# A 3x3 convolution moved from row windows reloaded from DRAM to 32x32 tiles of TensorE that read resident tiles

## The chip, the cores and the metric

One Trainium2 chip, 8 cores, one image of the batch on each; the cores exchange nothing. The metric is the device time in microseconds (us) of the slowest core, inputs already in DRAM. Everything is float32.

## What is computed

The reference, cut to what matters (x is 8 x 32 x 512 x 512; `_gn` is a group norm over 16 groups of two channels with the statistics of the whole image):

```python
# layer 0: gate from 2x2 pooling, 1x1 convolution of 64 channels, 7x7 attention over channel max and mean
x = x + _L0_conv_ref(_gn(x), mlp_w, mlp_b, conv_w, conv_b, convout_w, convout_b)
# layer 1: 3x3 convolution, 32 channels to 32, zero padding of the normalised image, bias
x = x + _L1_conv_ref(_gn(x), L1_conv_weight, L1_conv_bias)
```

The result of layer 0 is called y below. The second group norm needs the mean and variance of all of y before its first output, so the 3x3 convolution can start only when all of y is there.

## The kernel before, in words

The image lies in 64 tiles of 8 rows. A tile is 128 partitions x 1024 columns: partition = strip (4 strips of two rows each) x 32 + channel, columns = the strip's two rows of 512. One tile is 512 KB, so the 64 tiles of y (32 MB) do not fit in the on-chip memory. Three stages follow one another, each engine with a program of its own, semaphores between them.

Stage 1 loads every tile once, last tile first (L254), and takes `bn_stats` of it on VectorE (L655); the 22 tiles loaded last (16 slots of a ring and 6 extra slots) stay for stage 2.

Stage 2 runs 64 steps, a tile a step, and a tail in which the tiles still in the pipeline are finished. Per step TensorE does the 1x1 convolution (L521, L539), eight transposes (L531), one more (L549) and the 7x7 attention as matrix products over windows (L562 to L566). The pooled rows of a tile go out to DRAM on ScalarE's queue (L242) and come back as windows ("taps") on SyncE's queue (`load_taps`, L266 and L267: four DMAs a tile). A tile's taps need the pooled rows of the next tile. GpSimd adds the result to x in place (L347), which makes y; ScalarE squares it for the second norm (L460). SyncE's queue also stores every y tile (`store_y`, L273), loads x tiles 22 to 63 (`load_x`) and the first three windows of stage 3 (`load_window`, L300), one after the other in the order of its loop; a wait there holds up all that stands behind it.

Stage 3 is the 3x3 convolution. y was stored in DRAM in a second layout, in which the two rows of every neighbouring pair alternate by channel, so that a window of four rows x 32 channels lies on 128 partitions. For each of 64 chunks of 8 output rows one window load of 1 MB (L300, ring of 3) brings the y rows, each twice since windows overlap. A matrix product (L600) has 128 rows of weights (4 input rows x 32 channels) and 64 columns (2 output rows x 32 channels); two of them, g = 0 and 1, write the lower and the upper 64 partitions of one PSUM bank. Three taps (dx) accumulate. The loop is 64 chunks x 2 banks x 3 taps x 2 = 768 products of 512 columns. ScalarE empties each bank with the bias (L475) and stores each chunk (L485, the last one L480). The centre weight holds the identity too, which adds y itself; `win` is 2 columns wider than the image and its border columns hold the mean, so that padding falls out.

A product of float32 shows as two matmul records and two weight-load records in the trace. TensorE's weight loads are the records of the engine called PEld.

Of the kernel before, what the change touches and what calls it, by code (L numbers as in the profile page):

```python
# [15 lines left out]
ALU = mybir.AluOpType  # L16
# [25 lines left out]
PAIRS = ROWS // 2  # L42
W3 = W + 2
ROW_PAIRS = H // 2

XRING = 16
EXTRA = 6
MRING = 10
IMRING = 4
WRING = 3  # L50
# [9 lines left out]
LEAD_X = 6  # L60
LEAD_WIN = 4
FIRST_LOAD = XRING + EXTRA
# [3 lines left out]
CHUNKS = list(range(1, TILES)) + [0]  # L66


def x_slot(n):

    return XRING + n if n < EXTRA else (n - EXTRA) % XRING


def x_turn(n):
    return 0 if n < EXTRA else (n - EXTRA) // XRING


def slot_uses(slot):
    return len([n for n in range(TILES) if x_slot(n) == slot])


def x_count(n):

    return 16 * (slot_uses(x_slot(n)) + x_turn(n))


def build(nc, x, mlp_w, mlp_b, conv_wt, conv_b, att_wt, att_b, c3_wt, c3_b,
          ident_c, group_c, group_win_c, chscale_c, icentre_c, out):
    with ExitStack() as ctx:
# [13 lines left out]

        y_d = nc.dram_tensor("y_scratch", ((ROW_PAIRS + 1) * C * 2, W), F32, kind="Internal").ap()

# [6 lines left out]
        ps_parx, ps_pary = ps[:, 7, 256:260], ps[:, 7, 260:264]  # L112
# [6 lines left out]
        def c3_bank(i, u):  # L119
            return ps[:, i % 2 * 2 + u, :]  # L120

# [3 lines left out]
        group_win = sb("group_win", [P, P])  # L125
        chscale = sb("chscale", [P, 1])
        icentre = sb("icentre", [P, 64])
# [4 lines left out]
        c3_w = sb("c3_w", [P, 3, 64])  # L132
        c3_s = sb("c3_s", [P, 3, 64])
        c3_f = sb("c3_f", [P, 64])
# [10 lines left out]
        slots = sb("slots", [P, XRING * N + WRING * PAIRS * W3])  # L145
        xt = slots[:, 0:(XRING + EXTRA) * N].rearrange("p (s n) -> p s n", n=N)
        mixed = sb("mixed", [P, MRING, N])
        win = slots[:, XRING * N:].rearrange("p (s a w) -> p s a w", a=PAIRS, w=W3)
# [4 lines left out]
        work = sb("work", [P, 3, N])  # L153
        prod = work[:, 0:2, :]
        ot = work[:, 0:WRING, :].rearrange("p s (u w) -> p s u w", u=2)
# [16 lines left out]
        x_in = sems("x_in", XRING + EXTRA)  # L172
# [10 lines left out]
        pad_rows = sem("pad_rows")  # L183
# [21 lines left out]
        y_out = sems("y_out", XRING + EXTRA)  # L205

        win_in = sems("win_in", WRING)
        c3_done = sems("c3_done", 2)
        out_done = sems("out_done", 2)
        o_out = sems("o_out", WRING)  # L210


        def y_tile(k):

            return bass.AP(y_d.tensor, (k * SUB * C * 2 + 1) * W, [[2 * W, P], [2 * C * W - W, 2], [1, W]])

        def y_windows(k):
            return bass.AP(y_d.tensor, k * PAIRS * C * 2 * W, [[W, P], [2 * C * W, PAIRS], [1, W]])

        def y_border(last):  # L220
            at = (ROW_PAIRS * C * 2 + 1) * W if last else 0
            return bass.AP(y_d.tensor, at, [[2 * W, C], [1, W]])
# [25 lines left out]
        def _(sp):  # L248

            for i, n in enumerate(reversed(range(TILES))):  # L250

                if i >= XRING and n >= EXTRA:
                    sp.wait_ge(bnx_done, i - XRING + 1)
                sp.dma_start(xt[:, x_slot(n), :], x[n]).then_inc(x_in[x_slot(n)], 16)  # L254
# [14 lines left out]
            def store_y(n):  # L269
                slot = x_slot(n)  # L270

                sp.wait_ge(y_done, n + 1)
                sp.dma_start(y_tile(n), xt[:, slot, :].rearrange("p (r w) -> p r w", r=2)).then_inc(y_out[slot], 16)  # L273

            def load_x(n):
                slot = x_slot(n)

                sp.wait_ge(y_out[slot], 16 * x_turn(n))
# [3 lines left out]
            def load_window(i):  # L282
                k, slot = CHUNKS[i], i % WRING


                if k:
                    for n in ([0, 1, 2] if i == 0 else [min(k + 1, TILES - 1)]):
                        sp.wait_ge(y_out[x_slot(n)], 16 * (x_turn(n) + 1))

                if k in (0, TILES - 1):  # L290
                    sp.wait_ge(pad_rows, 32)

                if i == 0:

                    for n in range(EXTRA):
                        sp.wait_ge(y_out[x_slot(n)], 16)
                    sp.wait_ge(sq_done, EXTRA)
                if i >= WRING:
                    sp.wait_ge(c3_done[1], i - WRING + 1)
                sp.dma_start(win[:, slot, :, 1:1 + W], y_windows(k)).then_inc(win_in[slot], 16)  # L300


            for step in range(TILES + LAG_STORE):
# [15 lines left out]
            for i in range(WRING, TILES):  # L319
                if i == WRING:  # L320

                    sp.wait_ge(y_ready, 1)
                    sp.dma_start(y_border(False), mrow[0:2 * C:2, :]).then_inc(pad_rows, 16)
                    sp.dma_start(y_border(True), mrow[0:2 * C:2, :]).then_inc(pad_rows, 16)
                load_window(i)
# [3 lines left out]
        def _(pool):  # L329
            def rows_sum(n):  # L330
                slot = x_slot(n)
# [7 lines left out]
            for step in range(STEPS):  # L339
# [4 lines left out]
                if 0 <= n < TILES:  # L344
                    slot = x_slot(n)
# [8 lines left out]
        def _(act):  # L354
            def root(which, par):
# [5 lines left out]
                (ident[:, :], ident_c), (group[:, :], group_c), (group_win[:, :], group_win_c),  # L361
                (chscale[:, :], chscale_c), (icentre[:, :], icentre_c),
# [5 lines left out]
            ]  # L368
            assert len(small_loads) == SMALL_LOADS
# [4 lines left out]
            act.wait_ge(zeros_set, 4)  # L374
# [17 lines left out]
            for r in range(2):  # L392
                for dy in range(3):
                    row = r + dy
                    at = row // 2 * 64 + row % 2
                    loads.append((c3_w[at:min(at + 64, P):2, :, r * C:(r + 1) * C],
                                  c3_wt[dy].rearrange("d c o -> c d o")))
# [16 lines left out]
            for step in range(STEPS + 1):  # L414
# [42 lines left out]
                if 0 <= n < TILES:  # L457

                    act.wait_ge(y_done, n + 1)
                    act.activation(mixed[:, n % MRING, :], xt[:, x_slot(n), :], ACT.Square, bias=px[:, 8:9],  # L460
                                   accum_out=ysq[:, n:n + 1]).then_inc(sq_done, 1)
# [5 lines left out]
            for i, k in enumerate(CHUNKS):  # L467
                slot = i % WRING

                if i >= WRING:  # L470
                    act.wait_ge(o_out[slot], 16 * (i // WRING))
                for u in range(2):

                    act.wait_ge(c3_done[u], i + 1)
                    act.activation(ot[:, slot, u, :], c3_bank(i, u), ACT.Identity, bias=py[:, 9:10])\  # L475
                        .then_inc(out_done[u], 1)

                    if i == TILES - 1:
                        act.wait_ge(out_done[u], i + 1)
# [352 lines left out]
```

## Time and profile before

| | us |
|---|---|
| median of 3 runs (984.15 to 989.84) | 989.13 |
| the profiled execution | 983.06 |
| its span, first to last instruction, slowest core (6) | 981.2 |
| spans of the other cores | 967.2 to 980.2 |
| stage 1 and first parameters, to the first product of stage 2 at full step | 0 to 129.8 |
| stage 2 with its tail | 129.8 to 641.8 |
| stage 3 | 641.8 to 981.2 |

The profile is of one execution, on its slowest core, and its times count from the first instruction. PE is TensorE's matmul record, PEld its weight load, DVE VectorE, ACT ScalarE, POOL GpSimd, SPq and ACTq the DMA-issuing instructions of SyncE and ScalarE. Busy time of PE counts overlapping matmuls once. PEclk is the share of full speed that TensorE's clock was granted.

### The profile page before, as it was taken

What the parts mean: (1) busy time and instruction counts of PE and PEld (TensorE: products, weight loads), DVE (VectorE), ACT (ScalarE), POOL (GpSimd) and SP (SyncE); (2) the same over time, 40 slices, a digit from 0 to 9 for tenths busy, and PEclk for the clock granted to TensorE, in tenths of its full rate; (3) what the DMA queues carried; (4) which work ended last, traced back from release to release, by engine and by line L of the source; (5) the groups of instructions that cost most, each with busy time, mean ns of one, the idle gap of its engine ahead of it and who ended that gap; (6) DMA issues with size and microseconds to landing.
All of it is one profiled execution on the core that took longest, in us unless ns stands there. A gap on an engine that the chain in (4) does not pass through costs nothing.

```text
span 981.2 us, 10134 instructions; the slowest of 8 cores (967.2 to 981.2 us)
## 1 busy us (share of the span) xinstructions
PE 824.6 (84%) x3308; PEld 323.5 (33%) x3308; DVE 503.5 (51%) x746; ACT 363.5 (37%) x519; POOL 230.2 (23%) x132
## 2 busy tenths in 40 slices
PE   0000078999999999999999995799999999999998
PEld 0000034444444444444444441233333333333333
DVE  5687779888888888898888972210000000000000
ACT  0000033455555555555555553422222222222222
POOL 0000022354454454454455443300000000000000
PEclk9999999999999999999999998999999999999999
DMA  8999802565889999999999989748999999999996
GB/s 272 320 342 335 287 4 84 162 191 167 218 247 260 253 247 245 257 255 248 274 240 274 256 225 255 253 146 279 293 287 309 305 303 303 306 304 312 301 299 243
DMA packets 110559, 249.30 MB, mean 254 GB/s; under 512 B 12628, under 2 KB 21204, under 8 KB 110508
## 3 DMA queue, kind: packets, MB, share of 16 engines
q1 hardware_dynamic: 85632, 206.20, 72.1%
q10 hardware_dynamic: 24876, 42.46, 11.6%
q8 instruction: 27, 0.44, 0.2%
q14 instruction: 24, 0.20, 0.1%
HBM read 172.88 MB, written 75.74 MB: 253 GB/s over the span
## 4 chain that ended last, share of the span: by engine, by line
PE 78%; DMA 15%; ACT 2%; DVE 1%; ACTq 1%; SPq 1%; issue 1%; POOLq 0%; POOL 0%; DVEq 0%
PE ps L600 32%; PE ps L521 12%; PE ps L539 11%; DMA slots<-x_dram 10%; PE ps L562 6%; PE ps L531 6%; PE ps L566 5%; PE ps L564 5%; DMA slots<-y_scratch 2%; DMA im_low<-pooled_scratch 2%; ACTq L406 1%; DMA pooled_scratch<-statT 1%; ACT mixed L423 1%; DVE bnx L655 1%; PE ps L549 1%
## 5 line engine op out<-in xcount | busy, mean ns | idle before, releaser
L600 PE MATMUL ps<-slots,c_s 128*64 128x512 f32 x1024 | 243.9, 596 | 0.0
L347 POOL TENSOR_TENSOR slots<-slots,mixed 128x1024 f32<-128x1024 f32 x64 | 150.8, 2357 | 242.6 <-DVE hmax L712 209.9
L475 ACT ACTIVATE work<-ps,py 128x512 f32<-128x512 f32 x128 | 88.0, 687 | 250.9 <-PE ps L600 250.9
L600 PE MATMUL ps<-slots,c_f 128*64 128x512 f32 x512 | 133.5, 597 | 2.9 <-DMA slots<-y_scratch 2.9
L521 PE MATMUL ps<-slots,mix_s 128*128 128x512 f32 x256 | 128.5, 625 | 8.5 <-ACT mixed L423 8.5
L600 PEld LDWEIGHTS ps<-slots,c_s 128*64 128x64 f32 x1024 | 76.2, 137 | 145.4 <-issue 145.4
L539 PE MATMUL ps<-work,mix_s 128*128 128x512 f32 x256 | 122.1, 600 | 0.9 <-DVE work L732 0.9
L741 DVE SCALAR_TENSOR_TENSOR mixed<-mixed,ps 128x1024 f32<-128x1024 f32 x64 | 78.2, 1221 | 82.2 <-ACT ps L455 82.0
L335 POOL TENSOR_TENSOR vsum<-slots 128x512 f32<-128x512 f32 x64 | 81.5, 1273 | 161.7 <-DMA slots<-x_dram 113.7
L423 ACT ACTIVATE mixed<-ps,px 128x1024 f32<-128x1024 f32 x64 | 71.3, 1114 | 115.6 <-PE ps L539 115.6
L455 ACT ACTIVATE ps<-ps,attb 128x1024 f32<-128x1024 f32 x64 | 69.6, 1088 | 117.4 <-PE ps L566 79.8
L505 PE MATMUL ps<-px,group 128*128 128x1 f32 x2 | 0.6, 348 | 119.3 <-DVEq L620 119.3
L655 DVE BATCH_NORM_STATS2 bnx<-slots 128x6 f32<-128x512 f32 x128 | 81.9, 685 | 31.1 <-DMA slots<-x_dram 30.3
L732 DVE SCALAR_TENSOR_TENSOR work<-slots,px,ps 128x1024 f32<-128x1024 f32 x64 | 81.5, 1273 | 8.1 <-ACT ps L433 8.1
L562 PE MATMUL ps<-im_top,att_s 126*64 126x512 f32 x128 | 71.1, 638 | 15.9 <-DMA im_low<-pooled_scratch 14.1
L723 DVE TENSOR_REDUCE stat<-ps 128x32 f32<-128x1024 f32 x64 | 78.0, 1218 | 0.0
L724 DVE TENSOR_REDUCE stat<-ps 128x32 f32<-128x1024 f32 x64 | 77.8, 1215 | 0.0
L460 ACT ACTIVATE mixed<-slots,px 128x1024 f32<-128x1024 f32 x64 | 72.9, 1140 | 2.5 <-POOL slots L347 2.5
L521 PEld LDWEIGHTS ps<-slots,mix_s 128*128 128x128 f32 x256 | 43.9, 191 | 90.1 <-issue 90.1
L563 PE MATMUL ps<-im_low,att_s 126*64 126x512 f32 x128 | 71.2, 639 | 0.0
L531 PEld LDWEIGHTS ps<-ident,mixed 128*128 128x128 f32 x512 | 59.8, 141 | 34.1 <-issue 34.1
L565 PE MATMUL ps<-im_low,att_s 126*64 126x512 f32 x128 | 67.7, 611 | 0.0
(86 smaller groups left out, 630.6 us busy)
## 6 DMA issues: line engine op xcount, KB each, us to landing
slots<-y_scratch SPq DMA_DIRECT2D x64, 1024.0 KB, 8.9
slots<-x_dram SPq DMA_DIRECT2D x106, 512.0 KB, 17.3
y_scratch<-slots SPq DMA_DIRECT2D x64, 512.0 KB, 11.3
out_dram<-work ACTq DMA_DIRECT2D x63, 512.0 KB, 7.8
im_low<-pooled_scratch SPq DMA_DIRECT2D x64, 451.5 KB
im_top<-pooled_scratch SPq DMA_DIRECT2D x64, 224.0 KB
pooled_scratch<-zeros ACTq DMA_DIRECT2D x16, 260.0 KB
pooled_scratch<-statT ACTq DMA_DIRECT2D x128, 32.0 KB, 7.2
```

Source lines behind the costliest of these rows:

```text
L335: pool.tensor_tensor(vsum[:, n % 2, :], xt[:, slot, 0:W], xt[:, slot, W:N], ALU.add)\
L347: pool.tensor_tensor(xt[:, slot, :], xt[:, slot, :], mixed[:, n % MRING, :], ALU.add)\
L423: act.activation(mixed[:, n % MRING, :], ps_mix.rearrange("p a n -> p (a n)"), ACT.Identity, bias=px[:, 9:10]).then_inc(mixed_done, 1)
L475: act.activation(ot[:, slot, u, :], c3_bank(i, u), ACT.Identity, bias=py[:, 9:10])\
L521: pe.matmul(ps_mix[:, r, :], mix_s[:, 1, :], xt[:, slot, r * W:(r + 1) * W], start=True, stop=False)
L531: last = pe.transpose(ps_tr[:, b // CH, b % CH * P:b % CH * P + P], mixed[:, n % MRING, b * P:(b + 1) * P], ident[:, :])
L539: last = pe.matmul(ps_mix[:, r, :], mix_s[:, 0, :], prod[:, n % 2, r * W:(r + 1) * W], start=False, stop=True)
L562: pe.matmul(banks[0:64, 0, :], att_s[0:TAPS, 0, :], top, start=True, stop=True)
L600: last = pe.matmul(bank[64 * g:64 * g + 64, :], w, win[:, slot, 2 * g + u, dx:dx + W], start=(at == 0), stop=(at == 2))
L655: last = dve.bn_stats(bnx[:, n, r, :], xt[:, slot, r * W:(r + 1) * W])
L732: dve.scalar_tensor_tensor(out=prod[:, new % 2, :].rearrange("p (r w) -> p r w", r=2), in0=xt[:, x_slot(new), :].rearrange("p (r w) -> p r ...
L741: dve.scalar_tensor_tensor(out=mixed[:, n % MRING, :], in0=mixed[:, n % MRING, :], scalar=1.0, in1=att_banks(n).rearrange("p a n -> p (a n ...
```

## The change

Stage 3 reads y tiles where they lie. The ring of x tiles is 26 slots (before 16 and 6). The last 26 y tiles (38 to 63) stay resident after stage 2; only y tiles 0 to 37 are stored, in the layout of x, and they come back once each into slots that the convolution has freed. The convolution therefore runs from the last rows to the first. The second layout, the windows, and their border are gone.

A 3x3 output row is made of products of 32 x 32 weights: one input row's 32 channels (one strip's quarter of the partitions) to one output row's 32 channels (one quarter of PSUM's partitions). A phase makes one row (even or odd) of each strip of a group of four tiles, 16 output rows, in four PSUM banks; there are 32 phases, which alternate between banks 0 to 3 and 4 to 7. In a phase each of 9 taps (kind of input row x dx) is 16 products, one for each pair of quarters, and the 16 write 16 different places. The kinds "own" and "pair" take the row from the output's own strip, "next" from a neighbour strip, thus from another quarter of the partitions, so TensorE waits between the sixth and the seventh tap for the products before (`c3_half`). Products with dx of 0 and 2 have 511 columns; the outermost columns get their padding from `edges`, which VectorE adds after the bias.

Each phase's banks are emptied by ScalarE (two) and VectorE (two), VectorE adds the edges, and ScalarE issues four stores of 256 KB. SyncE's queue issues y stores and x loads at a pace of four in five steps (`paced`), from steps 7 and 10 on. c3_sum, made in stage 1, replaces the sum over input rows that the parameter products took.

The diff, cut to its core:

```diff
+XRING = 26
+OTRING = 4
+GROUP = 4
+GROUPS = TILES // GROUP
+PHASES = 2 * GROUPS
+STORED = TILES - XRING
+LAG_LOAD = 10
+PACE = 5, 4
+TAPS3 = [(kind, dx) for kind in ("own", "pair", "next") for dx in (1, 0, 2)]
+def paced(first, n):
+    return first + n * PACE[0] // PACE[1]
...
+        ot = mixed[:, 0:2 * OTRING, :].rearrange("p (s a) (b w) -> p s (a b) w", a=2, b=2)
...
+            def load_y(k):
+                slot = k % XRING
+                sp.wait_ge(y_out[slot], 16 * (k // XRING + 1))
+                held = k + XRING
+                group = held // GROUP - (held % GROUP == 0)
+                sp.wait_ge(c3_done, 2 * (GROUPS - group))
+                sp.dma_start(xt[:, slot, :], y_d[k]).then_inc(y_in[slot], 16)
...
-            for step in range(TILES + LAG_STORE):
+            for step in range(TILES + 2):
                 taps_first = step >= TILES - 4
                 if taps_first and step < TILES + 2:
                     load_taps(step - 2)
-                if step >= LAG_STORE:
-                    store_y(step - LAG_STORE)
-                if FIRST_LOAD <= step + LEAD_X < TILES:
-                    load_x(step + LEAD_X)
-                if 0 <= step + LEAD_WIN - TILES < WRING:
-                    load_window(step + LEAD_WIN - TILES)
+                for n in range(STORED):
+                    if paced(LAG_STORE, n) == step:
+                        store_y(n)
+                    if paced(LAG_LOAD, n) == step:
+                        load_x(n + XRING)
...
+            for k in reversed(range(STORED)):
+                load_y(k)
...
+            for f in range(PHASES):
+                slot, banks = f % OTRING, f % 2 * 4
+                if f >= OTRING:
+                    act.wait_ge(o_out[slot], 64 * (f // OTRING))
+                act.wait_ge(c3_done, f + 1)
+                act.activation(ot[:, slot, 0:2, :], ps[:, banks:banks + 2, :], ACT.Identity, bias=py[:, 9:10])\
+                    .then_inc(out_act, 1)
+                act.wait_ge(out_whole, f + 1)
+                for j in range(GROUP):
+                    act.dma_start(out_rows(f, j),
...
+            for f in range(PHASES):
+                group_at, odd, banks = (GROUPS - 1 - f // 2) * GROUP, f % 2, f % 2 * 4
...
+                if f >= 2:
+                    pe.wait_ge(out_act, f - 1)
+                    pe.wait_ge(out_dve, f - 1)
+                for at, (kind, dx) in enumerate(TAPS3):
+                    if at == 6:
+                        pe.wait_ge(c3_half, f + 1)
+                    for j in range(GROUP):
+                        for strip in range(SUB):
+                            tile, row, quarter, dy = input_row(group_at + j, odd, kind, strip)
+                            lanes = slice(quarter * C, quarter * C + C)
+                            w = c3_f[lanes, :] if (dy, dx) == (1, 1) else c3_s[lanes, dy, dx, :]
...
+                            to = ps[j * C:(j + 1) * C, banks + strip, :]
...
+                            last = pe.matmul(to, w, rows, start=(at == 0), stop=(at == 8))
+                    if at == 5:
+                        last.then_inc(c3_half, 1)
+                last.then_inc(c3_done, 1)
...
+                dve.tensor_scalar(ot[:, slot, 2:4, :], ps[:, banks + 2:banks + 4, :], py[:, 9:10], None, ALU.add)\
+                    .then_inc(out_dve, 1)
+                dve.wait_ge(out_dve, f + 1)
+                dve.wait_ge(out_act, f + 1)
+                ends = ot[:, slot, :, 0:W:W - 1]
+                dve.tensor_tensor(ends, ends, both, ALU.add).then_inc(out_whole, 1)
```

Three places show what moved. First TensorE in stage 3, before: a chunk's half is two products of 64 columns of weights for the centre tap (c_f) and four for the others (c_s).

```order
L583 MATMUL ps<-py,c_s 64x1 x6
L600 MATMUL ps<-slots,c_f 64x512 x2
L600 MATMUL ps<-slots,c_s 64x512 x4
L600 MATMUL ps<-slots,c_f 64x512 x2
L600 MATMUL ps<-slots,c_s 64x512 x4
```

The same place now, the parameter products and the first phase, which is the even rows of tiles 60 to 63.

```order
L550 MATMUL ps<-py,c_sum 128x1 x3
L593 MATMUL ps<-xt,c_f 32x512 x16
L593 MATMUL ps<-xt,c_s 32x511 x32
L593 MATMUL ps<-xt,c_s 32x512 x16
L593 MATMUL ps<-xt,c_s 32x511 x32
L593 MATMUL ps<-xt,c_s 32x512 x16
L593 MATMUL ps<-xt,c_s 32x511 x32
```

Six products for half a chunk of 8 rows have become 144 for a phase of 16 rows, and their weights are 32 x 32 instead of 128 x 64.

Then SyncE's queue near the end of stage 2, before: taps of a tile (L266, L267), a y store (L273) and a load of a window for stage 3 (L300).

```order
L266 DMA im_top<-pooled_scratch 112x1x512
L267 DMA im_top<-pooled_scratch 14x1x512
L266 DMA im_low<-pooled_scratch 112x1x1032
L267 DMA im_low<-pooled_scratch 14x1x1032
L273 DMA y_scratch<-slots 128x2x512
L300 DMA slots<-y_scratch 128x4x512
```

The same queue now: the last load of an x tile (L274) and the taps behind it.

```order
L274 DMA xt<-x_dram 128x1024
L260 DMA im_top<-pooled_scratch 112x1x512
L261 DMA im_top<-pooled_scratch 14x1x512
L260 DMA im_low<-pooled_scratch 112x1x1032
L261 DMA im_low<-pooled_scratch 14x1x1032
```

Behind its last x load (step 56) the queue issues nothing but taps until stage 2 ends; before, a y store followed the taps of every tile, six more stood at the end, and three windows of 1 MB between them.

## Rows read from the trace of the kernel before

**Rows 1.** Page: its head, TensorE's line, and the span in 40 slices.

```profile
span 981.2 us, 10134 instructions; the slowest of 8 cores (967.2 to 981.2 us)
...
PE 824.6 (84%) x3308; PEld 323.5 (33%) x3308; DVE 503.5 (51%) x746; ACT 363.5 (37%) x519; POOL 230.2 (23%) x132
...
PE   0000078999999999999999995799999999999998
```

**Rows 2.** Chain of waits, one step of stage 2: start us, us, what.

```profile
213.83 1.91 PE ps L521 x4
...
221.17 1.91 PE ps L521 x4
```

**Rows 3.** Chain of waits, the tail of stage 2.

```profile
591.36 9.89 DMA pooled_scratch<-statT
...
607.36 0.79 SPq L267
...
608.20 0.58 SPq L266
...
608.82 14.76 DMA im_low<-pooled_scratch
...
635.98 1.98 PE ps L497 x4
```

**Rows 4.** Chain of waits, first and last pieces of stage 3.

```profile
641.89 49.28 PE ps L600 x216
691.23 11.94 DMA slots<-y_scratch
...
787.08 190.91 PE ps L600 x888
...
978.01 0.69 ACT work L475
```

**Rows 5.** Waits of PE from 588 to 626, and ACT's timeline: waited, times, longest.

```profile
PE ps L562 <- DMA im_low<-pooled_scratch: 13.5, 4, 5.0
...
596.10 1.17 ACTq L242 DMA_DIRECT2D pooled_scratch<-statT  x2
```

**Rows 6.** Windows: us, busy (x records) by engine, PEclk, DMA share, GB/s.

```profile
588.00:626.00 38.00, 23.15 (x71) 6.93 (x70) 9.65 (x14) 13.86 (x20) 12.69 (x6) 0.82 0.97 274
...
654.00:668.00 14.00, 14.00 (x56) 4.43 (x54) 0.00 (x0) 2.90 (x5) 0.00 (x0) 0.81 0.77 252
...
700.00:975.00 275.00, 272.06 (x1268) 94.04 (x1266) 0.00 (x0) 72.18 (x105) 0.00 (x0) 1.00 0.92 301
```

**Rows 7.** Timeline of stage 3 behind a window wait: start us, us, engine, what.

```profile
703.21 0.20 PEld L600 LDWEIGHTS ps<-slots,c_f 128*64 128x64 f32 x4 [2.64 <-DMA slots<-y_scratch]
703.21 0.65 PE L600 MATMUL ps<-slots,c_f 128*64 128x512 f32 x2 [1.76 <-DMA slots<-y_scratch]
...
703.69 0.60 PE L600 MATMUL ps<-slots,c_f 128*64 128x512 f32 x2
704.12 0.60 PE L600 MATMUL ps<-slots,c_s 128*64 128x512 f32 x2
```

**Rows 8.** Timeline of the parameter products, one column each.

```profile
641.24 0.57 PEld L583 LDWEIGHTS ps<-py,c_s 128*64 128x64 f32 x12 [0.92 <-DVE c_s L762]
641.24 0.65 PE L583 MATMUL ps<-py,c_s 128*64 128x1 f32 x12
```

**Rows 9.** Page, costliest groups: busy us, mean ns of one, idle before.

```profile
L475 ACT ACTIVATE work<-ps,py 128x512 f32<-128x512 f32 x128 | 88.0, 687 | 250.9 <-PE ps L600 250.9
...
L741 DVE SCALAR_TENSOR_TENSOR mixed<-mixed,ps 128x1024 f32<-128x1024 f32 x64 | 78.2, 1221 | 82.2 <-ACT ps L455 82.0
```

**Rows 10.** DMA issues: count, KB each, median us to landing.

```profile
slots<-y_scratch SPq DMA_DIRECT2D x64, 1024.0 KB, 8.9
...
pooled_scratch<-statT ACTq DMA_DIRECT2D x128, 32.0 KB, 7.2
...
out_dram<-work ACTq DMA_DIRECT2D x2, 256.0 KB, 2.0
```

More of the change, by code:

```diff
@@ L204, in build, with out_rows @@
         sq_done = sem("sq_done")
[L205 to L222, printed above, removed]
+        y_out = sems("y_out", XRING)
+        y_in = sems("y_in", XRING)
+        c3_half = sem("c3_half")
+        c3_done = sem("c3_done")
+        out_act = sem("out_act")
+        out_dve = sem("out_dve")
+        out_whole = sem("out_whole")
+        o_out = sems("o_out", OTRING)
+        sums_set = sem("sums_set")
+        def out_rows(f, j):
+            tile = (GROUPS - 1 - f // 2) * GROUP + j
+            return bass.AP(out.tensor, tile * P * N + f % 2 * C * N, [[N, C], [64 * N, 2], [1, N]])
         def pooled_rows(k, copy):
@@ L391, in _ @@
             loads.append((att_w[5 * row:6 * row, 2, C:2 * C], att_wt[whole - row:whole, :]))
[L392 to L397, printed above, removed]
+            for s in range(SUB):
+                loads.append((c3_w[s * C:(s + 1) * C, :, :, :].rearrange("p a b o -> p (a b) o"),
+                              c3_wt.rearrange("a b c o -> c (a b) o")))
             assert len(loads) == WEIGHT_LOADS
@@ L579, in _ @@
             keep_warm(2)
             pe.wait_ge(agg_ready[1], 3)
-            for g in range(2):
-                for dx in range(3):
-                    last = pe.matmul(ps_pary[64 * g:64 * g + 64, 2:3], c3_s[:, dx, :], py[:, 4:5],
-                                     start=(dx == 0), stop=(dx == 2))
+            for dx in range(3):
+                last = pe.matmul(ps_pary[:, 2 + dx:3 + dx], c3_sum[:, dx, :, :].rearrange("c s o -> c (s o)"),
+                                 py[0:C, 7:8], start=True, stop=True)
@@ L760, in _ @@
             spread(1, chain, py, ps_pary)
-            scale(1, chain, py, ps_pary, 3)
-            dve.tensor_scalar(c3_s[:, :, :], c3_w[:, :, :], py[:, 5:6], None, ALU.mult).then_inc(agg_ready[1], 1)
-            for slot in range(WRING):
-                dve.tensor_scalar(win[:, slot, :, 0:W3:W3 - 1],
-                                  zeros[:, 0:2 * PAIRS].rearrange("p (a b) -> p a b", b=2),
-                                  py[:, 4:5], None, ALU.add)
-            dve.wait_ge(agg_ready[1], 3)
@@ L781 @@
-WEIGHT_LOADS = 2 * SUB + 7 + 6
+            dve.wait_ge(y_ready, 1)
+            both = edges[:, :].rearrange("p (s e) -> p s e", s=1).broadcast_to([P, SUB, 2])
+            for f in range(PHASES):
+                slot, banks = f % OTRING, f % 2 * 4
+                if f >= OTRING:
+                    dve.wait_ge(o_out[slot], 64 * (f // OTRING))
+                dve.wait_ge(c3_done, f + 1)
+                dve.tensor_scalar(ot[:, slot, 2:4, :], ps[:, banks + 2:banks + 4, :], py[:, 9:10], None, ALU.add)\
[4 more added lines that the diff above has]
+                dve.tensor_tensor(ends, ends, both, ALU.add).then_inc(out_whole, 1)
```

189 lines of the change are left out of this document (81 added, 108 removed).

## The prediction

> **What bounds the kernel now.** The page's head and slices come first [rows 1]: TensorE is busy 84% of the span, next to nothing in the first eighth (stage 1, loads), nearly all of the rest. The chain of waits, read in order of time, then says which work ends last in each stage. In stage 2 it is TensorE without a break: the first product of a step stands at 213.83 and that of the next at 221.17, so a step is 7.34 us of TensorE work [rows 2]. At the end of stage 2 it is DMA: the pooled rows go out (9.89 us) and the last taps come back (14.76 us) before the last steps can run [rows 3]. In stage 3 it is TensorE again, from 641.89 to 977.99, that is 336.1 us, with window loads as small interruptions [rows 4]. The waits, the windows and the timeline then give the prices.
>
> **Stage 3, the products.** In the undisturbed end of the stage 888 records take 190.91 us [rows 4], two every 0.430 us. The timeline shows why two: behind a wait, two matmuls start together at 703.21, two at 703.69, two at 704.12, each 0.60 long [rows 7]. Program order is g = 0 with its two passes, then g = 1 with its two. So the first passes of two products in different column halves start together, and the second pass of one does not hold up the first of the other. A product of 512 columns takes its part of the array 2 x 0.430 = 0.860 us. Before: 768 products / 2 x 0.860 = 330.2 us, and with 6 us of slower clock and window waits that is the 336.1.
>
> After: 32 phases x 9 taps x 16 products = 4,608. If the 16 products of a tap, all in different places of the array, run side by side, a tap is 0.860 us and the stage 288 x 0.860 = 247.7 us. The work shrinks because the weights before were a quarter zeros (an output row uses three of four input rows). This is the step on which most hangs, since the trace shows two places at work at once and never sixteen; the other end, two at once, would be 4,608 / 2 x 0.860 = 1,981 us. I take sixteen: in the rows of two places neither costs the other anything, as each pair starts within the same hundredth of a us and every 0.43 us.
>
> The records rise from 1,536 to 9,216, each with a weight load. To keep pace a load and a matmul must be started every 247.7 / 9,216 = 27 ns. The nearest row is the burst of 12 one-column products: 12 loads of 0.14 in 0.57, so 11 starts in 0.43, 39 ns each [rows 8]; there two places load 64 columns six times each, 78 ns a load and matmul in one place. Now a place loads 32 columns twice in 0.86 us. And four loads started within 0.06 us (0.20 less 0.14) [rows 7], 15 to 20 ns each. I take the feed as fast enough, at no cost; at 39 ns it is a rival below.
>
> The Trainium skill, "TensorE: Matmul & The Clock Gate", Part 3 (Packing small matmuls), states that matmuls start strictly in program order. By that each second pass would hold up the next product and stage 3 would be the 1,981 us above; the pair that starts together at 703.21 right behind a wait [rows 7] speaks against it. The same section reports 16 tiles at 10.6 times the rate of one.
>
> **Stage 3, what comes between.** Once a phase TensorE waits for its own products (before the seventh tap). The price is the end of the last matmul beyond the next start, 0.60 - 0.43 = 0.17; the uncovered first load, 0.48 - 0.43 = 0.05 [rows 7]; some 0.05 for the semaphore; and a spread of the 16 starts, 64 instructions at the pace of the four loads, 0.1 to 0.3. I take 0.45, so 32 x 0.45 = 14.4 us (bounds 0.2 and 1.0: 6 to 32). Behind the wait stand only TensorE's own next taps; ScalarE and VectorE have an 8 us phase for one emptying, so nobody else is late. The clock was granted 0.81 for some 15 us after stage 3 began [rows 6]: 15 x 0.19 = 2.9 us, kept. Stage 3: 247.7 + 14.4 + 2.9 = 265.0 us, against 336.1: -71.1.
>
> **Cover.** Emptying a phase is two banks on each engine: ScalarE 2 x 0.69 = 1.4, VectorE 1.2 for 1,024 columns [rows 9], edges some 0.3, four issues on ScalarE of 0.6 (two took 1.17 [rows 5]), together about 5 us beside a phase of 8.2. If a phase shrank below 5 this would bind; it cannot. DMA: before, 64 windows of 1 MB and 32 MB of results, 301 GB/s at a share of 0.92 [rows 6, 10]; now 38 tiles of 0.5 MB in and 32 MB out, half the bytes. Each y tile is asked for as soon as its slot is freed, about ten phases ahead of its use at first, and 8.9 us for 1 MB landed before [rows 10]. The window waits go; what is late next is nothing but TensorE.
>
> **Stage 2.** Its products, reductions and gates are the same, and a step stays 7.34 us since TensorE sets it [rows 2]; fewer stores and loads there save nothing. Its tail does change. From 588 to 626 PE waited 13.5 us for taps, while DMA was 0.97 busy and the clock 0.82 [rows 5, 6]. Now no y store, no window and no x load runs then. The last pooled rows are issued at 596.10 to 597.27 [rows 5]; landing 7.2 us (median) or, on idle queues, about 2 [rows 10]; then two tiles' taps, eight issues of 0.58 to 0.79 = 5.5 us [rows 3]; then landing 4 to 5. The last tile starts at 609 to 614 instead of 608.82 + 14.76 = 623.6 [rows 3]: a gain of 9 to 14. I take 13, as the queues are nearly idle; bounds 5 and 18 (13.5 plus 4 for the clock). Stage 1 has the same loads, small constants and memory traffic: 0, bounds -2 and +2.
>
> **The two ends of stage 3.** The parameter chain between the last square and the first product stays within 0.3 us. At the end, before: 3.2 us from the last product to the end of the span [rows 1, 4]. Now: emptying 1.2, edges 0.3, four issues 2.3, and 1 MB landing, 3.5 at 300 GB/s and at least 2.0 [rows 10]: 7.3, so +4.
>
> **Sum.** Against the profiled execution: 983.1 - 71.1 - 13 + 4 = 903.0. The median of the runs lies 6.1 above it; I add half of that and predict 906 us.
>
> **The rivals.** B, the clock. With full weights and sixteen streams the array works harder than in the rows, and the granted clock fell to 0.81 just when stage 3 began [rows 6]. If it stays there: 247.7 / 0.81 = 305.8, plus 14.4, so 320.2 instead of 265.0: 961 us. Against it: with the same products it was back at 1.00 for the 275 us that follow [rows 6]. The Trainium skill, same page, Part 1 (the HAM clock gate), says that a peak-current limit takes a die to 13/16 once three of its cores run dense matmuls and holds it while the load lasts; the row has that level, yet not held.
>
> C, the array runs fewer than sixteen. Place: the front of TensorE, or the paths to row groups which no row shows sharing a column. A second pass waiting in each place could fill the front's room for waiting instructions. At eight at once: 495.4 + 17.3 = 512.7, 247.7 more: 1,154 us. It decides from about twelve: the kernel is as slow as before if stage 3 takes 348, thus 331 for the products, 247.7 x 16 / 331 = 12.0 places. For it: only two are shown. Against it: they cost each other nothing.
>
> D, the feed. At 39 ns for each load and matmul: 9,216 x 0.039 = 359 + 17.3 = 377, 112 more: 1,018 us.
>
> E, the tail gains nothing and the waits cost 1 us a phase: 906 + 13 + 18 = 937; part of the forecast's own range.
>
> **Chances.** The forecast (with E) 0.54, B 0.24, C 0.11, D 0.07, and 0.04 for a mixture of them that cancels and leaves the time within 1%. The forecast's own range is 880 to 937: 880 if the waits cost 0.2, the tail gives 18 and the end +2, and the run is a low one. The range over all, 878 to 978, holds the forecast, B and a partly slowed feed. Faster by over 1% (about what a measurement of this kernel can tell from no change) 0.78, within 1% 0.04, slower 0.18.
>
> **What would show it.** In the profile after: L593 with 9,216 records; a tap of 32 records every 0.86 us and a phase of 8.2; PEclk 1.00 there; PE's waits for itself near 0.3 to 0.5 a phase; few or no waits for y loads; the first product (L531) of the last tile's attention near 612 and DMA's share well under 0.97 in the tail. A phase of 10 us at 0.81 is B; a phase of 16 at full clock is C; starts evenly 35 to 40 ns apart are D. A stage 3 over 348 us makes the prediction wrong in sign.

## The result, and the profile after

Four runs of the changed kernel have a median of 1001.74 us, four of the kernel before 988.14. The ratio of the two is 1.011, 95% interval 1.007 to 1.016: slower by a little over 1%, where 906 us, 8% less time, was predicted. (A run of 1117.57 us, in which half of the cores got a lower clock, is left out of the ratio, and in the experiments, where some cores got 0.81 of the clock for about 160 us of stage 3, stages and holes are compared over the other cores, called those at full clock.)

Medians over the 8 cores of the two profiled executions, in us, stage by stage:

| | before | after | difference | predicted |
|---|---|---|---|---|
| first product of stage 2 at full step | 131.0 | 133.1 | +2.1 | 0 |
| from there to the first product of stage 3 | 508.3 | 495.7 | -12.6 | -13 |
| stage 3, first start to last end | 333.3 | 349.6 | +16.3 | -71 |
| from there to the end | 3.3 | 8.2 | +4.9 | +4 |

All of the miss is in stage 3. The page of the kernel after, head, TensorE, slices, instruction queue, the product groups and two of the DMA groups:

```profile
span 993.5 us, 25377 instructions; the slowest of 8 cores (979.3 to 993.5 us)
...
PE 819.3 (82%) x10980; PEld 395.9 (40%) x10980; DVE 550.4 (55%) x815; ACT 310.6 (31%) x423; POOL 230.1 (23%) x132
...
PE   0000068999999999999999997999898989999996
...
q8 instruction: 86, 1.41, 0.6%
...
L593 PE MATMUL ps<-xt,c_s 32*32 32x511 f32 x8180 | 321.1, 606 | 19.3 <-issue 17.2
...
xt<-y_scratch SPq DMA_DIRECT2D x38, 512.0 KB, 7.1
```

Against [rows 1] TensorE is busy a little less, and its slices in stage 3 have become 8s and 9s in turn. A matmul record is 606 ns long, as before. Its idle time has no releaser: "issue", the engine waited for nothing that the profile shows. The instruction queue fetched 86 blocks, 1.41 MB; the same line of the kernel before is this:

```profile
q8 instruction: 27, 0.44, 0.2%
```

The chain of waits after: a step of stage 2, the tail, a place in the middle of stage 3, and its end.

```profile
213.55 1.91 PE ps L490 x4
...
220.88 1.91 PE ps L490 x4
...
603.29 5.67 DMA pooled_scratch<-statT
...
610.99 3.79 DMA im_low<-pooled_scratch
614.83 0.64 PE ps L531
...
699.92 4.45 PE ps L593 x121
704.37 3.12 issue
707.49 1.97 PE ps L593 x9
...
913.25 9.75 PE ps L593 x266
923.00 0.04 issue
923.04 9.75 PE ps L593 x261
...
985.44 1.30 DVE mixed L788
```

A step of stage 2 is 7.33 us, as in [rows 2]. In the tail the last taps take 3.79 us where they took 14.76 [rows 3], and the last attention starts at 614.83. At the end of stage 3 a phase is 9.80 us from start to start (9.75 and 0.04), at full clock, where 8.2 was forecast. And in the middle there are holes such as the 3.12 us at 704.37. The windows show the tail, the part of stage 3 with y loads, one hole in it, and the undisturbed end, in the columns of [rows 6]:

```profile
590.00:624.00 34.00, 28.37 (x106) 10.10 (x105) 15.38 (x24) 20.23 (x30) 19.17 (x9) 1.00 0.44 120
...
640.00:875.00 235.00, 215.68 (x5804) 118.40 (x5804) 29.14 (x40) 22.29 (x20) 0.00 (x0) 0.97 0.58 177
697.00:715.00 18.00, 14.74 (x345) 6.70 (x326) 1.70 (x3) 1.37 (x2) 0.00 (x0) 0.81 0.50 178
880.00:980.00 100.00, 99.43 (x2954) 59.72 (x2938) 14.58 (x20) 11.15 (x10) 0.00 (x0) 1.00 0.49 113
```

In the tail the DMA share is 0.44 instead of 0.97, the clock 1.00 instead of 0.82. In the last 100 us TensorE is busy without a break, and still a phase costs 9.80. So there are two losses: a phase is too long by itself, and something makes holes in the phases up to 875 us, which is the time in which y loads run. What DMA moved around the hole at 704 us, in 40 slices of 0.45 us from 697 on:

```profile
DMA  1000000473699999899999999999410000000000
GB/s 36 0 0 0 0 0 0 27 46 46 237 282 300 319 391 346 319 382 428 382 391 410 419 428 428 419 428 382 164 46 18 27 0 0 0 0 0 0 0 0
```

Four y loads land between 701 and 710 at up to 428 GB/s, and in their middle TensorE runs dry. By its single transfers the instruction queue fetched a block at 697.03 and the next at 705.17, though a block of 256 instructions lasts 4.4 us here. TensorE starts again about 2 us after the late block. Summing the stretches of more than 0.8 us between two starts of L593 gives 14 to 20 of them and 24 to 35 us on each core; below these are "the holes". (In the kernel before there are none to four such stretches of L600 on a core, and each ends with the landing of a window.) At a hole the clock can fall to half for some microseconds, 13.7 us in all on core 6 and never on core 0; the groups of L593 in the two windows, with min/median/max of their duration, show it in the 1058:

```profile
L593 PE MATMUL ps<-xt,c_s x289: 585/608/1058, 696.5 to 714.1; 32*32 32x511 f32 x113, 32*32 32x512 f32 x32
```

```profile
L593 PE MATMUL ps<-xt,c_s x2628: 587/587/612, 879.5 to 979.8; 32*32 32x511 f32 x140, 32*32 32x512 f32 x48
```

Where the holes stand says what they are. The 8 cores have 132 of them. Counting all of TensorE's instructions, 120 begin at the 174th or 175th of a block of 256, whatever the core; the other 12 follow one of these within 14 matmul records. TensorE starts again 2.2 to 3.6 us (median 2.4) after the fetch of a block began, and that fetch began 6.6 us (median) after the one before. They are not waits for y: TensorE waits for y loads only ahead of an even phase, no hole stands there, and the list of its waits from 640 to 980 has one line:

```profile
PE ps L593 <- issue: 18.0, 13, 3.1
```

### The profile page after: what moved, and what is told of

The parts are those of the page before. It is cut to its first block, busy times and chain, and to the rows that moved or that the text cites. A ratio compares the mean times of both kernels' runs of the same rounds, so it can differ in the third digit from the quotient of the medians.

```text
span 993.5 us, 25377 instructions; the slowest of 8 cores (979.3 to 993.5 us)
## 1 busy us (share of the span) xinstructions
PE 819.3 (82%) x10980; PEld 395.9 (40%) x10980; DVE 550.4 (55%) x815; ACT 310.6 (31%) x423; POOL 230.1 (23%) x132
## 3 DMA queue, kind: packets, MB, share of 16 engines
q8 instruction: 86, 1.41, 0.6%
## 4 chain that ended last, share of the span: by engine, by line
PE 80%; DMA 10%; issue 3%; DVE 2%; SPq 2%; ACT 2%; ACTq 1%; POOLq 0%; POOL 0%; DVEq 0%
PE ps L593 33%; PE ps L490 12%; PE ps L508 11%; DMA xt<-x_dram 9%; PE ps L531 6%; PE ps L500 6%; PE ps L535 5%; PE ps L533 5%; SPq L248 1%; DVE bnx L649 1%; ACTq L381 1%; ACT mixed L398 1%; PE ps L518 1%; DMA pooled_scratch<-statT 1%; DMA im_low<-pooled_scratch 0%
## 5 line engine op out<-in xcount | busy, mean ns | idle before, releaser
L593 PE MATMUL ps<-xt,c_s 32*32 32x511 f32 x8180 | 321.1, 606 | 19.3 <-issue 17.2
L593 PEld LDWEIGHTS ps<-xt,c_s 32*32 32x32 f32 x8180 | 167.1, 104 | 149.5 <-issue 75.0
L323 POOL TENSOR_TENSOR xt<-xt,mixed 128x1024 f32<-128x1024 f32 x64 | 150.8, 2357 | 226.9 <-DVE hmax L715 209.4
L490 PE MATMUL ps<-xt,mix_s 128*128 128x512 f32 x256 | 130.1, 632 | 8.5 <-ACT mixed L398 8.5
L508 PE MATMUL ps<-prod,mix_s 128*128 128x512 f32 x256 | 122.4, 601 | 0.9 <-DVE prod L735 0.9
L311 POOL TENSOR_TENSOR vsum<-xt 128x512 f32<-128x512 f32 x64 | 81.4, 1273 | 168.7 <-DMA xt<-x_dram 118.9
L649 DVE BATCH_NORM_STATS2 bnx<-xt 128x6 f32<-128x512 f32 x128 | 81.2, 682 | 36.1 <-DMA xt<-x_dram 35.4
L735 DVE SCALAR_TENSOR_TENSOR prod<-xt,px,ps 128x1024 f32<-128x1024 f32 x64 | 81.5, 1273 | 9.0 <-ACT ps L408 9.0
L435 ACT ACTIVATE mixed<-xt,px 128x1024 f32<-128x1024 f32 x64 | 73.0, 1141 | 5.1 <-POOL xt L323 5.0
L532 PE MATMUL ps<-im_low,att_s 126*64 126x512 f32 x128 | 68.6, 618 | 0.0
```

The costliest lines, as they stand in the source:

```text
L311: pool.tensor_tensor(vsum[:, n % 2, :], xt[:, slot, 0:W], xt[:, slot, W:N], ALU.add)\
L323: pool.tensor_tensor(xt[:, slot, :], xt[:, slot, :], mixed[:, n % MRING, :], ALU.add)\
L490: pe.matmul(ps_mix[:, r, :], mix_s[:, 1, :], xt[:, slot, r * W:(r + 1) * W], start=True, stop=False)
L508: last = pe.matmul(ps_mix[:, r, :], mix_s[:, 0, :], prod[:, n % 2, r * W:(r + 1) * W], start=False, stop=True)
L593: last = pe.matmul(to, w, rows, start=(at == 0), stop=(at == 8))
L649: last = dve.bn_stats(bnx[:, n, r, :], xt[:, slot, r * W:(r + 1) * W])
```

## The experiments

A place is one 32 x 32 block of TensorE, and the front is what stands ahead of the places: the handing out of instructions and the room in which they wait. Two theories went in. First, TensorE's instructions are handed out one after another at some 15 to 16 ns each, so that a tap of 16 products (64 instructions: two passes, each with a weight load) takes 1.0 us however many places are free. Second, a stage that uses up 59 instructions a microsecond depends on instruction blocks that arrive on time, and y loads make them late. Rivals: places that slow one another, a wait at half a phase that costs it all, holes that are waits for y in disguise, a front that no longer reaches all places.

**No y loads.** From the changed kernel; it leaves out the loads, and the waits for them:

```diff
-            for k in reversed(range(STORED)):
-                load_y(k)
...
-                if odd == 0:
-                    for k in range(group_at - 1, group_at + (GROUP if f == 0 else GROUP - 1)):
-                        if 0 <= k < STORED:
-                            pe.wait_ge(y_in[k % XRING], 16 * (y_turn(k) + 1))
```

> Leaves out the 38 loads of y tiles in stage 3 and the waits for them, so tiles 0 to 37 are computed from the y tiles that happen to lie in the slots; every product, store and wait between engines stays. Theory 1 (the gaps of 0.8 to 3.7 us between matmul starts, 25 to 35 us a core, come from TensorE's instruction blocks arriving late behind the y loads' data): the gaps vanish, every phase is 9.8 us as the last ten are in the changed kernel, and stage 3 is 314 us instead of 348 to 353. Rival (the gaps come from TensorE's own instruction stream, such as block borders): gaps and stage 3 unchanged at about 350.

Median 977.46 us. Stage 3 takes 315.7 to 318.5 us on the six cores at full clock, with 0 to 2 us of holes. The chain (core 2) has the same phase of 9.80 to the end:

```profile
899.62 9.75 PE ps L587 x262
909.37 0.04 issue
909.41 9.75 PE ps L587 x262
```

The holes belong to the y loads: 32 of the 349.6 us. The long phase does not.

Two cores of this run had 0.81 of the clock for 161 us, and no hole. Their undisturbed phase (core 4) is 11.55 us:

```profile
702.12 11.51 PE ps L587 x277
713.63 0.04 issue
713.67 11.52 PE ps L587 x280
```

This bears on the first theory, below.

**Gentler y loads.** Two edits, each alone: half of the loads of a group are let go a phase earlier, or a load waits for the one before to land.

```diff
-                sp.wait_ge(c3_done, 2 * (GROUPS - group))
+                sp.wait_ge(c3_done, 2 * (GROUPS - group) + (held - 1) % GROUP // 2 * -1 + 1)
```

> Nothing left out. The y loads are asked for two at a phase instead of four at every second phase: the same bytes, in bursts of 1 MB instead of 2 MB. Theory 1 (instruction blocks late behind a burst of data): gaps shrink to a third or less, stage 3 320 to 330, the kernel 20 us or more below the changed one. Rival (the amount of y data counts, not the burst): gaps as before, 25 us and more, no change of time.

```diff
                 sp.wait_ge(c3_done, 2 * (GROUPS - group))
+                if k < STORED - 1:
+                    sp.wait_ge(y_in[(k + 1) % XRING], 16 * (y_turn(k + 1) + 1))
```

> Nothing left out. A y load is issued only when the one before has landed, so at most one of 512 KB is in flight. Theory 1: nearly no gap over 0.8 us, stage 3 314 to 322 us, the kernel 955 to 965. Rival (amount of data or block borders): about 350 and no change.

Two a phase: median 995.95; only two cores had the full clock, with stages of 349.2 and 338.3 and holes of 27 and 16 us. One in flight: median 992.22; full-clock cores 338.0 to 343.1, holes of 14 to 19. Both gave less than expected: one load at a time halves the holes and no more. How many loads run at once matters, but it isn't enough to spread them.

**Place by place.** The three dx taps of one place stand in a row, then the next place.

```diff
-                for at, (kind, dx) in enumerate(TAPS3):
...
-                    for j in range(GROUP):
-                        for strip in range(SUB):
+                for kinds in range(3):
...
+                    for j, strip, (at, (kind, dx)) in [(j, strip, tap) for j in range(GROUP) for strip in range(SUB)
+                                                       for tap in list(enumerate(TAPS3))[3 * kinds:3 * kinds + 3]]:
```

> Nothing left out; the three dx products of a kind are issued one behind the other for each of the 16 places, instead of 16 places for each dx. Theory 2 (TensorE holds a limited number of waiting products, about 17, since the pattern of matmul starts repeats every 34 records): with three in a row for one place only about 6 places are busy at a time, a set of 48 products takes 3 x 0.86 x 16/6, some 6 to 7 us, and a phase about 20 us: stage 3 600 us or more. Rival (each place has its own queue, with room for three products): phases stay at 9.8 us.

3392.92 us; stage 3 takes 2750 us on most cores, far more than expected. The timeline (core 6) shows it:

```profile
1499.05 1.06 PE L594 MATMUL ps<-xt,c_s 32*32 32x511 f32 x2
1499.06 1.06 PE L594 MATMUL ps<-xt,c_f 32*32 32x512 f32 x1
1499.90 1.06 PE L594 MATMUL ps<-xt,c_s 32*32 32x511 f32 x2
1499.91 1.06 PE L594 MATMUL ps<-xt,c_f 32*32 32x512 f32 x1
1500.76 1.06 PE L594 MATMUL ps<-xt,c_s 32*32 32x511 f32 x2
```

Three records start together every 0.86 us: three places at work, at half the clock (a record of 1.06 instead of 0.59). 2750 / 4,608 is 0.597 us a product, against 2 x 0.86 in its place, so 2.9 places. The front of TensorE does not look past many waiting products. This is rival C of the prediction; it is real, and the changed kernel escapes it by its order alone, in which sixteen neighbours go to sixteen places. The order of the changed kernel with strip outside and j inside was tried too:

```diff
-                    for j in range(GROUP):
-                        for strip in range(SUB):
+                    for strip in range(SUB):
+                        for j in range(GROUP):
```

> The 16 products of a tap in the other order: strip outside, output tile inside, so that neighbours in program order go to different columns of TensorE and read the same lanes. Nothing left out. Theory (instructions are handed out one after another at a fixed rate): nothing changes, undisturbed phases of 9.7 to 9.9 us, stage 3 within 5 us of the changed kernel's 349.6 at full clock. Rival (weight loads of one row of places stand behind each other, and the order by rows or columns matters): the phase moves by more than 0.3 us either way.

1004.91 us in one run. The undisturbed phase is 9.80 again, stage 3 351.6 to 358.2 at full clock with holes of 24 to 30 us. Which of the sixteen comes first makes no difference to the phase.

**Fewer places.** Seven of the nine taps with 8 or with 12 places instead of 16; the products of the last two tiles of a group, or of the last one, are left out there.

```diff
-                    for j in range(GROUP):
+                    for j in range(GROUP if at in (0, 8) else GROUP // 2):
```

> Leaves out half of the products of seven of the nine taps (output tiles 2 and 3 of each group get two taps instead of nine), so that those taps fill 8 places instead of 16. Theory (the places wait for instructions to be handed out one after another: 16 products take about 1.01 us, though one takes 0.86): with 8 places the tap falls to 0.86 to 0.90 us and an undisturbed phase from 9.80 to about 8.6 us. Rival (each place by itself takes 1.01 us for a product, since its weights are loaded between two): the tap stays at 1.0 us and the phase at 9.7 to 9.8 us. Fewer instructions are fetched too, 72 fewer products of 144 a phase at most: gaps over 0.8 us next to the y loads fall from 25 to 35 us to under 15 by the theory of late instruction blocks.

```diff
-                    for j in range(GROUP):
+                    for j in range(GROUP if at in (0, 8) else GROUP - 1):
```

> As the kernel with 8 places, but with 12 in the seven taps between: leaves out a quarter of the products of those taps. A phase was 9.80 us with 16 places everywhere and 8.47 us with 8 in seven taps. Theory (TensorE's instructions are handed out at a fixed rate, 64 of them, 16 products of two weight loads and two passes each, in the 1.00 us of a full tap, so 15.7 ns each; a tap is the longer of that and the 0.81 to 0.86 us of one product): 12 products hand out in 0.75 us, below the product, so the phase stays at 8.4 to 8.6 us, the same as with 8 places. Rival (every place more slows all of them alike, for instance by a shared port of the weights or of the rows): the phase lies halfway, 9.0 to 9.3 us. Gaps beside the y loads: 53 instructions a microsecond, so more of them than with 8 places (0 to 1 us) and fewer than with 16 (25 to 35 us).

913.92 and 940.92 us, every core at full clock. The chains, 8 places (core 1) and then 12 places (core 6):

```profile
866.95 8.43 PE ps L593 x174
875.37 0.04 issue
875.42 8.43 PE ps L593 x174
```

```profile
884.73 8.62 PE ps L593 x213
893.36 0.04 issue
893.40 8.63 PE ps L593 x219
```

A phase of 8.47 with 8 places, 8.67 with 12, 9.80 with 16. Four places more cost 0.20, the next four 1.13. That is no crowding in which every place slows all others alike, by which 12 would lie near 9.1. At full clock it looks like the longer of two times: the product, or the handing out of 64 instructions in 1.00 us. But the cores at 0.81 of the clock contradict a fixed pace of handing out. There a product takes 0.86 / 0.81 = 1.06 us, longer than 1.00, so that a phase should be 9 x 1.06 and a wait of 0.8 to 1.0 (next experiment), 10.3 to 10.5 us. It is 11.55. Counted by the starts of L593 in the middle of a phase, a tap takes 1.04 us at full clock and 1.24 at 0.81: one product (0.86 and 1.06) plus 0.18 both times. The two taps behind the wait at half a phase take only 0.88 (1.06 at 0.81), about one product, as if the front had filled up during the wait. So with all sixteen in use a place stands empty for some 0.18 us between two products. A front with room for about sixteen products would do that, since a place's next product could come in only after its last one had left; that is rival C's mechanism. No run separates this room from the pace at which it is filled. Holes: 0 to 1 us with 8 places, 9 to 14 with 12.

**No wait at half a phase.** The next taps take the other row of their own strip (so the output is another), and `c3_half` is gone; in a second kernel the y loads are gone as well.

```diff
+                return tile, 1 - odd, strip, 2 if odd else 0
...
-                    if at == 6:
-                        pe.wait_ge(c3_half, f + 1)
```

> The three next taps take the other row of their own strip instead of the neighbour's (another output), so that the wait at half a phase is gone. Theory: the wait costs its start gap of 0.65 us less the 0.0 to 0.1 us of a normal start, and the refilling of the places behind it: phases of 9.80 us fall to 9.1 to 9.3 us, stage 3 by 16 to 22 us. Rival (the wait is free, since the tap in front of it is draining anyway): phases stay at 9.7 to 9.8 us.

> No y loads and no wait at half a phase (both edits together, the products read what the ring holds, another output). With the y loads and without the wait the phases were 9.0 us at the shortest, and 9.0 to 10.8 us in the last nine, when no load ran any more. Theory (the instruction blocks keep up only to some rate even with no load beside them: 59 a microsecond went without a gap, 64 doesn't): gaps stay, phases of 9.0 to 9.6 us on average, stage 3 of 290 to 310 us. Rival (only the loads make blocks late): phases of 9.0 us throughout, stage 3 of 288 to 291 us at full clock, and gaps over 0.8 us of 0 to 2 us.

With y loads, stage 3 took 338.7 to 346.8 us at full clock, in a run of 993.81. One emptying by ScalarE to the next shows the shortest phases, here in its timeline (core 4):

```profile
908.46 1.12 ACT L448 ACTIVATE mixed<-ps,py 128x1024 f32<-128x1024 f32 x1 [8.38 <-PE ps L588]
...
917.46 1.11 ACT L448 ACTIVATE mixed<-ps,py 128x1024 f32<-128x1024 f32 x1 [7.89 <-PE ps L588]
```

9.00 us, the shortest phase seen: the wait costs 0.80 a phase, or 26 us in all. Yet stage 3 fell by some 6 us, since the holes grew to 33 to 44 us. Without y loads too (median 960.82) it took 309.4 to 311.2 at full clock, only some 8 less than without y loads alone, and not the 288 of 32 phases of 9.00; the chain has small pieces of issue everywhere (core 4):

```profile
922.44 0.62 issue
923.06 8.68 PE ps L582 x241
931.74 0.46 issue
```

All 40 holes of this run stand at the same 174th or 175th instruction of a block. So 64 instructions a microsecond is more than the fetch keeps up with even with no load beside it; a stage that runs at 59 has next to nothing to spare.

**Wider places.** If the front and the fetching of instructions are the bounds, fewer and wider instructions are the cure. Own and pair taps read one strip and can feed both output rows at once, as 32 x 64 products (8 places, 6 taps); only the next taps stay 32 x 32. A phase is both rows of two tiles, 96 products instead of 144 for the same 16 rows; y loads are let go 1 MB a phase.

```diff
+                for at, (row, dx) in enumerate([(row, dx) for row in range(2) for dx in (1, 0, 2)]):
+                    for j in range(2):
+                        for strip in range(SUB):
+                            lanes = slice(strip * C, strip * C + C)
+                            last = product(ps[j * 64:(j + 1) * 64, banks + strip, :], c3_m[lanes, row, dx, :],
+                                           xt[lanes, (base + j) % XRING, row * W:(row + 1) * W], dx, at == 0, False)
...
+                for dx in (1, 0, 2):
+                    for j in range(2):
+                        for odd in range(2):
+                            for strip in range(SUB):
+                                tile, row, quarter, dy = input_row(base + j, odd, "next", strip)
```

> Own and pair taps as 32x64 products (8 places, 6 taps a phase), next as 32x32 (16 places, 3 taps): 96 products a phase instead of 144, the same output, y loads let go 1 MB a phase instead of 2 MB every second one. Theory (a tap costs about 1.01 us whatever its width, and late blocks of instructions cost 25 to 35 us beside y loads because 59 instructions are eaten a microsecond): an undisturbed phase is 9 taps and a wait again, 9.3 to 9.8 us, a third fewer instructions halve the gaps: stage 3 of 305 to 325 us on cores at full clock, where the changed kernel has 349.6, and the time 955 to 985 us. Rival (the gaps come from the loads' bytes alone, not from how many instructions are fetched): the gaps stay at 25 to 35 us, stage 3 of 335 to 350, time 985 to 1000 us. Second rival (the wider product is slower by itself): undisturbed phases over 10.5 us, stage 3 over 360.

Eight runs: 927.12 to 951.92, median 949.87, beside eleven of the kernel before on the same chip at 976.18 to 1090.85, median 1007.19. Where all cores had the full clock, it was 927.12 against 976.18, 977.09 and 983.71, 5 to 6% faster. Over the single cores at full clock the span has a median of 922.0 (42 cores) against 972.5 (68 cores). Stage 3 takes 284.5 to 289.1 us there, holes 1 to 4 us. Chain (core 4), and a window of it on core 4 and on core 2, which had 0.81 of the clock:

```profile
881.75 8.81 PE ps L579 x187
890.56 0.04 issue
890.60 8.82 PE ps L579 x187
```

```profile
640.00:780.00 140.00, 137.85 (x3009) 53.53 (x2989) 23.33 (x32) 17.84 (x16) 0.00 (x0) 1.00 0.70 232
```

```profile
640.00:780.00 140.00, 138.35 (x2536) 49.89 (x2528) 18.91 (x26) 14.48 (x13) 0.00 (x0) 0.81 0.62 199
```

By the starts a tap of eight 32 x 64 products takes 0.86, though they fill TensorE as sixteen small ones do: what costs is the number of products, not how full the array is. The phase is 8.86, below the 9.3 that was expected, and DMA moves 232 GB/s, more than the 166 of the changed kernel in the same stretch, with hardly a hole (3.3 us on this core in the whole stage). So the bytes alone do not make blocks late; it takes them and the rate at which instructions are used up (the wide kernel's loads also go two a phase, which alone left 16 and 27 us of holes):

| kernel | instructions a us | holes with y loads, us | without |
|---|---|---|---|
| 8 places | 42 | 0 to 1 | |
| wide | 43 | 1 to 4 | |
| 12 places | 54 | 9 to 14 | |
| changed kernel | 59 | 24 to 35 | 0 to 2 |
| no wait at half | 64 | 33 to 44 | 9 to 12 |

(Products of a phase, four instructions each, over its undisturbed time: 88 / 8.47, 96 / 8.86, 116 / 8.67, 144 / 9.80, 144 / 9.00. Holes on cores at full clock.)

## Why the prediction was wrong, step by step

**The step that failed first: "I take the feed as fast enough, at no cost."** A tap of 16 products was put at 0.860 us. It takes 1.00 on the average of a phase (9.00 without its wait, for 9 taps), 15.6 ns for each of 64 instructions. With 12 places, (8.67 - 0.80 - 2 x 1.00) / 7 gives 0.84, with 8 places 0.81, if the wait costs the same there; so the product itself was priced well. The slip stands in the prediction's own row: four loads that started within 0.06 us, 15 to 20 ns each [rows 7], were held against the 27 ns allowed for "a load and a matmul", while 15 to 20 ns is the price of one instruction and two of them are 30 to 40. Rival D, at 39 ns for the two [rows 8], is of this kind and too dear: a tap of 1.25. That the feed costs 0.14 a tap is shown; whether by its pace or by its room is open, and the cores at 0.81 of the clock speak against a fixed pace alone. Cost: 288 x 0.14 = 40 us.

**The second: a resource left out.** The prediction counted 9,216 records with their loads and never asked where 18,432 instructions come from. The instruction queue's line stood on the page of the kernel before, with 27 blocks. It now has 86, and the stage uses a block in 4.4 us. What it cost beyond the phases of 9.80: 349.6 - 32 x 9.80 = 36 us, 32 of them gone without y loads. The Trainium skill, "Runtime: NRT & Kernel Launch", section Instruction fetch mechanics, says that fetching is hidden, because the sequencer hands instructions out more slowly (some 20 cycles each) than blocks arrive. By that there would be no holes; the runs here agree up to about 43 instructions a microsecond and differ from 54 on with loads beside it, and at 64 without.

**The waits at half a phase** were put at 0.45 each, bounds 0.2 and 1.0. They cost 0.80: inside the bounds, 11 us more than taken. That part of it is a slower refilling of the places, which had been taken as 0.1 to 0.3, is likely and not shown.

These terms close: 247.7 + 40.3 (taps) + 25.6 (waits) + 36 (late blocks, with the half clock behind them and the start of the stage) = 349.6, the last term being what the first three leave over. The 2.9 us of slow clock at the start did not come.

**Sixteen places at once** was right, and with it the step on which "most hangs". 144 x 0.86 / 9.80 is 12.6 products at a time, waits included. The Trainium skill, "TensorE: Matmul & The Clock Gate", Part 3, says that matmuls start strictly in program order, by which the stage would have been 1,981 us; it was 349.6. The 10.6 times of one tile that the Trainium skill reports in the same section for 16 tiles was reached here and passed, with 12.6.

**Rival C** (a limited front) exists: 2.9 places when products of one place stand in a row. In the changed kernel its example had eight places at once, and it was to decide from about twelve; 12.6 were at work, so it did not cost what was feared, but it may well be what makes a tap 1.00 instead of 0.86. **Rival B** (clock at 0.81) is not in the profile after. On another chip some cores had it for about 160 us, with the kernel before too: it cost the wide kernel 24 us (946.1 against 922.0) and the kernel before 32 (1004.7 against 972.5). So it came with both kernels, and not with the change.

**Tail and end** were right: -12.6 for -13 (taps on idle queues), +4.9 for +4. **Cover** was right: nothing waited for an emptying or, visibly, for a y load. The sentence "what is late next is nothing but TensorE" was true of engines and not of its instructions.

What stays open: what in the front costs the 0.14 a tap; and why a y load delays a block by up to 4 us, whether at the DMA engines or in memory. No run separates these. That late blocks cause the holes rests on their places (120 of 132 at one position of the blocks, the others right behind), on the table above and on the holes' going with the loads.

## What to carry to other kernels

When a product is cut into smaller ones, count instructions as well as columns: a pass is a weight load and a matmul, and here 16 small places gave 16 products (64 instructions) a microsecond where 18.6 products were counted on. Count instruction blocks too, and what loads run beside them: at 43 instructions a microsecond they hardly ever came late, at 54 they did. The remedy here was the widest tile that wastes nothing, which made a 1% loss into a 5% gain.

## What the runs showed of the hardware that was not expected

- Mixing 32 x 64 and 32 x 32 products in a phase costs little: with 0.84 to 0.86 for a wide tap, 6 of them + 3 x 1.00 + 0.80 = 8.84 to 8.96, measured 8.86. The parts are not known well enough to say that a switch costs nothing.
- With about three places at work TensorE was busy 95% of the time and its clock stood at half (1.2 GHz) nearly throughout stage 3 of the kernel that goes place by place, on its page:

```profile
PEclk9999999755555555555555555555555555555555
```

- At a hole of 3.7 us (703.8 to 707.5) the clock was granted at half for 6.8 us (706.6 to 713.4), so that a hole can cost more than its length.
